# Fourteen split sums a block in place of eight, eight of their low parts made by an accumulating DMA

## The diff under test

Fourteen of the 32 sums are split. Six low parts (chunks 3, 7, 11, 19, 23, 27) are made by VectorE as before. For eight others (2, 6, ..., 30) ScalarE writes the high part, then minus the high part into the buffer of the low part, and GpSimd issues a DMA that adds the whole sum to it; the very last of them is subtracted by VectorE. Chunks 15 and 31, split before, are multiplied whole. W2 is loaded in six parts, the split chunks' part into the ring of sums, where it is split once before the blocks begin; two buffers of the prologue move into the ring too.

```diff
-SPLIT_CHUNKS = range(3, CHUNKS, 4)
+SPLIT_CHUNKS = (3, 7, 11, 19, 23, 27)
+DMA_SPLITS = tuple(range(2, CHUNKS, 4))
+SPLITS = DMA_SPLITS + SPLIT_CHUNKS
+WHOLE = tuple(range(0, CHUNKS, 4)) + tuple(range(1, CHUNKS, 4)) + (15, 31)
 SPLIT_BUFS = 2
 HI_LAG, LO_LAG = 2, 4
+MINUS_LAG, DMA_LOW_LAG = 3, 4
...
+            def dma_low(b, c):
+
+                n = b * len(DMA_SPLITS) + DMA_SPLITS.index(c)
+                if b == blocks - 1 and c == DMA_SPLITS[-1]:
+                    return
+                pool.wait_ge(d_minus_ok, n + 1)
+                pool.dma_start(d_lo[:, n % SPLIT_BUFS, :], sum_slot(c), accum_op=ALU.add).then_inc(d_lo_ok[n % SPLIT_BUFS], 16)
...
                     if c - DMA_RUN in DMA_SUMS and not (first(b) and c == DMA_SUMS[0] + DMA_RUN):
                         pool.wait_ge(dma_sum_ok, (b * len(DMA_SUMS) + DMA_SUMS.index(c - DMA_RUN)) * 16)
+                    if c - DMA_LOW_LAG in DMA_SPLITS:
+                        dma_low(b, c - DMA_LOW_LAG)
+                    elif CHUNKS + c - DMA_LOW_LAG in DMA_SPLITS and not first(b):
+                        dma_low(b - 1, CHUNKS + c - DMA_LOW_LAG)
                     if not IN_DMA_SUM[c]:
                         add(b, c)
...
+            def d_high(b, c):
+                k = DMA_SPLITS.index(c)
+                n = b * len(DMA_SPLITS) + k
+                if k >= SPLIT_BUFS:
+                    await_mix(act, b, DMA_SPLITS[k - SPLIT_BUFS])
+                elif not first(b):
+                    await_mix(act, b - 1, DMA_SPLITS[k - SPLIT_BUFS])
+                await_sum(act, b, c)
+                round_off(d_hi[:, n % SPLIT_BUFS, :], sum_slot(c), d_hi_ok)
+
+            def d_minus_high(b, c):
+                n = b * len(DMA_SPLITS) + DMA_SPLITS.index(c)
+                act.wait_ge(d_hi_ok, n + 1)
+                act.activation(d_lo[:, n % SPLIT_BUFS, :], d_hi[:, n % SPLIT_BUFS, :].bitcast(F32), ACT.Copy, scale=-1.0
+                               ).then_inc(d_minus_ok, 1)
...
+                    if c - HI_LAG in DMA_SPLITS:
+                        d_high(b, c - HI_LAG)
...
+                    if c - MINUS_LAG in DMA_SPLITS:
+                        d_minus_high(b, c - MINUS_LAG)
...
             def mix(b, par, c):
...
+                elif c in DMA_SPLITS:
+                    k = b * len(DMA_SPLITS) + DMA_SPLITS.index(c)
+                    te.wait_ge(d_hi_ok, k + 1)
+                    if b == blocks - 1 and c == DMA_SPLITS[-1]:
+                        te.wait_ge(d_end_lo_ok, 1)
+                    else:
+                        te.wait_ge(d_lo_ok[k % SPLIT_BUFS], (k // SPLIT_BUFS + 1) * 16)
+                    hi, lo = d_hi[:, k % SPLIT_BUFS, :], d_lo[:, k % SPLIT_BUFS, :]
...
+                if c in SPLITS:
+                    w = SPLITS.index(c)
+                    mm = passes(acc[par][:], w2_hi[:, w, :], w2_lo[:, w, :], hi, lo, **ends)
                 else:
-                    mm = te.matmul(acc[par][:], w2_sb[:, c, :], sum_slot(c), **ends)
+                    mm = te.matmul(acc[par][:], w2_sb[:, WHOLE.index(c), :], sum_slot(c), **ends)
```

More of the change, by code:

```diff
@@ L140, in build @@
         w1_lo = sb("w1_lo", [P, CHUNKS, P], F32R)
-        w2_sb = sb("w2_sb", [P, CHUNKS, D])
-        w2_hi = sb("w2_hi", [P, len(SPLIT_CHUNKS), D], F32R)
-        w2_lo = sb("w2_lo", [P, len(SPLIT_CHUNKS), D], F32R)
+        w2_sb = sb("w2_sb", [P, len(WHOLE), D])
+        w2_hi = sb("w2_hi", [P, len(SPLITS), D], F32R)
+        w2_lo = sb("w2_lo", [P, len(SPLITS), D], F32R)
         wa = sb("wa", [P, 3 * D + EXPERTS])
@@ L168, in build @@
         tab_rstd = sb("tab_rstd", [tab_p, tab_tiles])
-        tab_xn = sb("tab_xn", [tab_p, tab_tiles, D])
-        tab_xnT = sb("tab_xnT", [P, tab_tiles, tab_p])
+        tab_xn = ring_flat[0:tab_p, 0:tab_tiles * D].rearrange("p (j d) -> p j d", j=tab_tiles)
+        tab_xnT = ring_flat[:, PART_SLOTS * BLK:PART_SLOTS * BLK + tab_tiles * tab_p].rearrange(
+            "p (j r) -> p j r", j=tab_tiles)
+        w2_raw = ring_flat[:, PART_SLOTS // 2 * BLK:PART_SLOTS // 2 * BLK + len(SPLITS) * D].rearrange(
+            "p (n d) -> p n d", n=len(SPLITS))
         ids = sb("ids", [P, blocks * TILES], I32)
@@ L218, in build @@
         s_lo = sb("s_lo", [P, SPLIT_BUFS, BLK], F32R)
+        d_hi = sb("d_hi", [P, SPLIT_BUFS, BLK], F32R)
+        d_lo = sb("d_lo", [P, SPLIT_BUFS, BLK], F32R)
         z = [ctx.enter_context(nc.psum_tensor(f"z{i}", [P, BLK], F32)) for i in range(ZBUFS)]
@@ L262, in build @@
         dma_sum_ok = sem("dma_sum_ok")
+        d_hi_ok, d_minus_ok, d_end_lo_ok = (sem(n) for n in ("d_hi_ok", "d_minus_ok", "d_end_lo_ok"))
+        d_lo_ok = [sem(f"d_lo_ok_{n}") for n in range(SPLIT_BUFS)]
         w2_hi_ok, w2_lo_ok, s_hi_ok, s_lo_ok = sem("w2_hi_ok"), sem("w2_lo_ok"), sem("s_hi_ok"), sem("s_lo_ok")
@@ L331, in _ @@
                          w1.rearrange("e d f -> d e f")).then_inc(w1_in, 16)
-            sp.dma_start(w2_sb[:], w2.rearrange("e (c f) d -> f (e c) d", f=P)).then_inc(w2_in, 16)
+            w2_v = w2.rearrange("e (c f) d -> f c e d", f=P)
+            each = CHUNKS // EXPERTS
+            for n in (0, 1):
+                sp.dma_start(w2_sb[:, n * EXPERTS:(n + 1) * EXPERTS], w2_v[:, n]).then_inc(w2_in, 16)
+            sp.dma_start(w2_sb[:, 2 * EXPERTS:], w2_v[:, 3, 3::4]).then_inc(w2_in, 16)
+            sp.dma_start(w2_raw[:, 0:EXPERTS], w2_v[:, 2]).then_inc(w2_in, 16)
+            for n in (0, 1):
+                sp.dma_start(w2_raw[:, EXPERTS + 3 * n:EXPERTS + 3 * n + 3], w2_v[:, 3, each * n:each * n + 3]
+                             ).then_inc(w2_in, 16)
             sp.dma_start(ids[:, TILES:], tok_v[:, TILES:]).then_inc(ids_in, 16)
@@ L548, in _ @@
             act.wait_ge(b2_twice_ok, 1)
-            act.wait_ge(w2_in, 16)
-            round_off(w2_hi[:], w2_sb[:, SPLIT_CHUNKS.start:SPLIT_CHUNKS.stop:SPLIT_CHUNKS.step, :], w2_hi_ok)
+            act.wait_ge(w2_in, 6 * 16)
+            round_off(w2_hi[:], w2_raw, w2_hi_ok)
             for k in range(TOPK):
@@ L560, in body @@
                         s_high(b - 1, CHUNKS + c - HI_LAG)
+                    if c - HI_LAG in DMA_SPLITS:
+                        d_high(b, c - HI_LAG)
+                    elif CHUNKS + c - HI_LAG in DMA_SPLITS and not first(b):
+                        d_high(b - 1, CHUNKS + c - HI_LAG)
+                    if c - MINUS_LAG in DMA_SPLITS:
+                        d_minus_high(b, c - MINUS_LAG)
+                    elif CHUNKS + c - MINUS_LAG in DMA_SPLITS and not first(b):
+                        d_minus_high(b - 1, CHUNKS + c - MINUS_LAG)
                     if c == ACT_AT["yT"] and not first(b):
@@ L574, in _ @@
             run_blocks((act, body))
+            d_high(blocks - 1, DMA_SPLITS[-1])
             for c in range(CHUNKS - HI_LAG, CHUNKS):
@@ L759, in _ @@
             w1_low(range(6, EXPERTS))
-            low(w2_lo[:], w2_sb[:, SPLIT_CHUNKS.start:SPLIT_CHUNKS.stop:SPLIT_CHUNKS.step, :], w2_hi[:], w2_hi_ok, 1, w2_lo_ok)
+            low(w2_lo[:], w2_raw, w2_hi[:], w2_hi_ok, 1, w2_lo_ok)
             def body(b, par, rows_left=True, front_left=True):
@@ L795, in _ @@
             run_blocks((dve, body))
+            low(d_lo[:, 1], sum_slot(DMA_SPLITS[-1]), d_hi[:, 1], d_hi_ok, blocks * len(DMA_SPLITS), d_end_lo_ok)
             for c in range(CHUNKS - LO_LAG, CHUNKS):
@@ L887, in mix @@
             def mix(b, par, c):
+                ends = dict(start=c == MIX_ORDER[0], stop=c == MIX_ORDER[-1])
                 if c in SPLIT_CHUNKS:
-                    n = SPLIT_CHUNKS.index(c)
-                    te.wait_ge(s_lo_ok, b * len(SPLIT_CHUNKS) + (n + 1))
+                    k = b * len(SPLIT_CHUNKS) + SPLIT_CHUNKS.index(c)
+                    te.wait_ge(s_lo_ok, k + 1)
+                    hi, lo = s_hi[:, k % SPLIT_BUFS, :], s_lo[:, k % SPLIT_BUFS, :]
+                elif c in DMA_SPLITS:
[6 more added lines that the diff above has]
+                    hi, lo = d_hi[:, k % SPLIT_BUFS, :], d_lo[:, k % SPLIT_BUFS, :]
                 else:
```

## The computation

```python
logits = x @ Wg                       # 8 experts
top_p = top_k(softmax(logits), 2); top_p /= top_p.sum(-1)
for i in range(2):
    w_in = x * top_p[..., i:i+1]
    h = gelu(einsum('btd,edf->ebtf', w_in, W1) + b1)   # all 8 experts, dff 512
    out += einsum('ebtf,efd->btd', h, W2) + b2_sum
```

## Where the time went without the edit

| | |
|---|---|
| median time | 912.83 us |
| profiled execution: time, span | 911.56 us, 909.8 us |
| TensorE (PE) busy | 887.4 us, 98% |
| VectorE (DVE) busy | 831.6 us, 91% |
| ScalarE (ACT) busy | 706.2 us, 78% |
| GpSimd (POOL) busy | 630.5 us, 69% |
| share of PE in the chain that ended last | 95% |
| granted TensorE clock over the span | 0.994 |

### Its profile

One profiled execution on the slowest core, in us unless ns is written; L12 is line 12 of the kernel. 1 busy time (PEld: TensorE's weight loads), 2 busy tenths in 40 slices (PEclk: granted clock), 3 DMA queues, 4 the chain that ended last, 5 costly groups with the idle time before them and its releaser, 6 DMA issues.

```text
span 909.8 us, 10780 instructions
## 1 busy us (share of the span) xinstructions
PE 887.4 (98%) x3486; PEld 603.0 (66%) x3486; DVE 831.6 (91%) x1264; ACT 706.2 (78%) x818; POOL 630.5 (69%) x606
## 2 busy tenths in 40 slices
PE   6699999999999999999999999999999999999998
PEld 4466766667667666766667676666766766676664
DVE  5889989999998999999899998999999899999985
ACT  2568888787878878788787888878787887878884
POOL 3458768786776777577686766778577677746755
PEclk9889999999999999999999999999999999999999
DMA  7844352534525254343535425353452525424351
GB/s 230 179 97 98 73 125 61 129 78 93 104 63 116 66 127 93 70 107 68 128 70 115 103 61 117 68 126 74 94 105 67 125 53 128 92 47 88 68 101 35
DMA packets 42972, 87.32 MB, mean 96 GB/s; under 512 B 11886, under 2 KB 22130, under 8 KB 42915
## 3 DMA queue, kind: packets, MB, share of 16 engines
q0 software_dynamic: 18752, 66.33, 35.6%
q1 hardware_dynamic: 24162, 20.30, 7.7%
HBM read 29.47 MB, written 6.82 MB: 40 GB/s over the span
## 4 chain that ended last, share of the span: by engine, by line
PE 95%; DVE 2%; DMA 1%; POOL 1%; issue 1%; SPq 0%; ACT 0%; POOLq 0%
PE acc L900 36%; PE z L805 13%; PE z L807 13%; PE z L806 13%; PE acc L806 3%; PE acc L807 3%; PE acc L805 3%; PE even L812 2%; PE odd L863 1%; PE odd L847 1%; PE odd L849 1%; PE odd L848 1%; PE even L833 1%; PE odd L812 1%; POOL rows L366 1%; PE odd L833 1%
## 5 line engine op out<-in xcount | busy, mean ns | idle before, releaser
L498 ACT ACTIVATE ring<-ring,cols 128x1024 f32<-128x1024 f32 x512 | 573.6, 1144 | 154.2 <-DVE ring L687 152.4
L687 DVE TENSOR_TENSOR ring<-z,w_raw 128x1024 f32<-128x1024 f32 x512 | 604.3, 1214 | 39.4 <-DMA ring<-ring 16.3
L397 POOL TENSOR_TENSOR ring<-ring 128x512 f32<-128x512 f32 x320 | 445.3, 1434 | 197.3 <-ACT ring L498 109.6
L900 PE MATMUL acc<-ring,w_sb 128*128 128x512 f32 x768 | 391.1, 592 | 0.0
L805 PE MATMUL z<-x_hi,w_hi 128*128 128x512 f32 x512 | 336.4, 657 | 2.6 <-DVE ring L687 2.5
L807 PE MATMUL z<-x_hi,w_lo 128*128 128x512 f32 x512 | 203.1, 397 | 0.0
L806 PE MATMUL z<-x_lo,w_hi 128*128 128x512 f32 x512 | 202.9, 396 | 0.0
L900 PEld LDWEIGHTS acc<-ring,w_sb 128*128 128x128 f32 x768 | 145.0, 189 | 36.1 <-issue 2.6
L805 PEld LDWEIGHTS z<-x_hi,w_hi 128*128 128x128 f32 x512 | 98.0, 191 | 82.1 <-issue 58.4
L806 PEld LDWEIGHTS z<-x_lo,w_hi 128*128 128x128 f32 x512 | 98.2, 192 | 75.4 <-issue 71.8
L599 DVE TENSOR_TENSOR s_lo<-ring,s_hi 128x512 fp32r<-128x512 f32 x128 | 114.4, 894 | 7.8 <-ACT s_hi L462 7.8
(11 more groups left out here) (116 smaller groups left out, 554.8 us busy)
## 6 DMA issues: line engine op xcount, KB each, us to landing
ring<-ring POOLq DMA_DIRECT2D x96, 512.0 KB, 4.6
w_raw<-gate_by_token SPq DMA_DIRECT2D x15, 512.0 KB, 3.6
out_h<-w_raw SPq DMA_DIRECT2D x16, 256.0 KB, 2.3
row_q_k_v_by_id<-ring SPq DMA_DIRECT2D x5, 448.0 KB
w_raw<-in_L_ffn_W SPq DMA_DIRECT2D x1, 2048.0 KB, 8.5
rows<-row_q_k_v_by_id,ids_now POOLq DMA_INDIRECT x60, 4.1
ring<-in_L_tok_pe SPq DMA_DIRECT2D x2, 280.0 KB
row_q_k_v_by_id<-ring SPq DMA_DIRECT2D x5, 52.0 KB
```

The costliest lines, as they stand in the source:

```text
L397: pool.tensor_tensor(sum_slot(c), sum_slot(c), part_slot(c), ALU.add).then_inc(s_ok, 1)
L498: act.activation(both_slots(c), both_slots(c), ACT.Gelu, bias=b1_col[:, c:c + 1]).then_inc(g_ok, 1)
L687: dve.tensor_tensor(both_slots(c), both, gate_all[:, par], ALU.mult).then_inc(zs_ok, 1)
L900: mm = te.matmul(acc[par][:], w2_sb[:, c, :], sum_slot(c), **ends)
```

## On the chip

Change in run time: +19.0%.

The changed kernel takes 1086.78 us (median of four runs, 1078.87 to 1094.1) against 912.73 us beside it. The ratio is 1.1905, with a 95% interval from 1.1862 to 1.1948. The forecast was 905 us, with a range of 894 to 925.

What follows compares the result with a forecast made beforehand. The prediction took TensorE to bound the kernel: 96 more splits at 0.16 us save 15.4 us, giving 897.4 us, and some 8 us of waits for low parts bring it to 905 us, range 894 to 925.

Steps and rivals of the forecast that it cites:

- The saving on TensorE: In TensorE's stream, each split in place of a whole product saves 0.16 us; 96 more save 15.4 us, giving 897.4 us.
- All fit, each with little room: ScalarE's copies (137 us on 706 busy) and GpSimd's issues (116 us on 630) fit in the 897.4 us.
- The late landing: DMA-made low parts land near 458.5 us, TensorE's product is due about 454 us; such waits take some 8 us.
- The way to a slower kernel: TensorE waits for every low part in each block's first 24 chunks: 1.7 us a block, 925 us; slower, chance 0.35.

## Looking back

### Why the prediction was wrong

**The main cause.** Low parts that land too late for TensorE cost 117.7 us of the 174: when TensorE multiplied minus the high part without waiting for the landing (the low part left out, with all copies, issues and transfers kept), the time fell from 1086.8 to 969.1 us. GpSimd's issues and the transfers cost another 60.8 us even where TensorE did not wait for them: without these DMAs the kernel took 908.3 us. Of these 60.8 us, 40.3 us came from the issue's place in the queue alone, as it stood behind the wait for a pair's DMA (the one that adds the sums of two chunks) and not ahead of it. The shares hold in this order of edits; on the whole change, with TensorE still waiting, the issue's place alone gave back 25.0 us.

**The saving on TensorE: the size was too large.** The prediction took 0.16 us for each of 96 more split sums, 15.4 us and 897.4 us in all. Without the low parts' DMAs TensorE was busy 875.9 us in place of 887.4 us, 11.5 us less, and the kernel took 908.3 us, 4.4 us less than the kernel before beside it (912.7 us). In the two profiles 15.4 - 11.5 = 3.9 us were not saved in TensorE's busy time, and its idle time rose from 22.4 to 30.4 us. What ended these idle times was not followed up; ScalarE was busy 89% of that run's span in place of 78%.

**"All fit, each with little room": a step that failed.** The prediction added the new issues to GpSimd's busy time, compared the sum with the span and put their cost at nothing; it was 60.8 us. Busy share was not the limit: with the issues in it, GpSimd is busy 68% in the slow kernel (735.8 us against 630.5 us). In every timeline it takes its instructions in the order of its program, and one stretch of that is a loop: pair DMA issued, landed, waited for, addition, next pair DMA. Before, a turn with no other wait in it took 5.99 us for four chunks (GpSimd's timeline in the kernel before; L392 issues a pair's DMA, L397 adds):

```profile
425.82 0.87 POOL L392 DMA_DIRECT2D ring<-ring  x1
...
430.59 1.28 POOL L397 TENSOR_TENSOR ring<-ring 128x512 f32<-128x512 f32 x1 [2.45 <-DMA ring<-ring]
431.81 0.88 POOL L392 DMA_DIRECT2D ring<-ring  x1
```

That was just under the 6.08 us that TensorE needed for them without the next block's front part, its gather, attention, norm and gates (four chunks at 1.56 us, the distance between two unsplit products in the trace before, less 0.16 us for one split). The new issue behind the wait made a turn 7.03 us, in the run without TensorE's wait for the landing, where TensorE needed 5.92 us. These turns are typical: of those with no other wait, 33 in the trace before have a median of 5.95 us (5.80 to 7.14), and 50 in that run one of 7.00 us. The front part's matmuls fall in some of these turns too, so the two times alone do not show that the loop set the pace. TensorE's own waits show that it was held up: its weight loads for split products stood idle 48.1 us in that run (no releaser named), 11.1 us with the issue ahead of the wait and 4.6 us without these DMAs. With the issue ahead a turn was 6.23 us, and the time 928.9 us. The last 20.6 us, from there to the 908.3 us without these DMAs, were not split between issues and transfers.

The Trainium skill's page "Perfetto Trace Analysis", section "DMA Instruction — SWDGE (GPSIMD)", says that the profiled end of a DMA instruction on GpSimd is the end of generating descriptors and not of moving data. The trace agrees: the issues took 0.97 us on GpSimd, and the data landed 3.3 us after the issue. Both had to be placed in the schedule, the first in GpSimd's queue and the second before the product.

**The late landing: the mechanism was right, the size was off, and this is the term that failed most.** The prediction read from the trace that a low part issued behind the wait at 454.64 us would land near 458.5 us for a product due at 454 us, and took 8 us for it in the whole kernel; it measured 117.7 us. It priced the lateness as most of a lead given up, without saying how often that is paid. It recurs: the profile lists 61 waits among the 127 low parts made by a DMA, up to 3.4 us long. The waits read as a circle, which no run took apart: TensorE has no lead any more, VectorE starves behind it (its waits for `z` grew from 8.0 to 151.0 us), GpSimd waits for ScalarE's copy (107.0 us), and the next low part is late too.

**The clock made the waits dearer.** Its mean fell from 0.994 to 0.937. Against the run without these DMAs, with the same 3582 matmuls, TensorE was busy 939.8 - 875.9 = 63.9 us longer and idle 111.9 us longer. Part of that busy time is the lower clock: matmuls behind a wait of 3.29 us followed at 0.43 us in place of 0.23 us, at a granted clock of 0.50, though behind 31 of the 61 waits the granted clock stayed at 1.00. The Trainium skill's page "TensorE: Matmul & The Clock Gate", section "HAM oscillation — how this bites in real kernels", describes a kernel whose waits for DMAs return with every tile and throttle the clock each time. The trace agrees in part: here some of the returning waits did so, not each; with the waits for the landing gone the clock was 0.995.

**The way to a slower kernel.** The prediction named it, waits for every low part that leave `z` without lead, but priced it at 1.7 us a block. The waits for landings alone cost 117.7 / 16 = 7.4 us a block, and against the sum of 897.4 us the kernel lost (1086.8 - 897.4) / 16 = 11.8 us a block, with GpSimd's loop in it, which no rival of the prediction had.

**Does room cure it?** Mostly. With the products three places later, in three buffers, the whole change took 989.4 us; with the issue ahead of the wait alone 1061.8 us; with both 950.7 us, still 4% slower than before.

### What to carry to other kernels

Before work moves to an engine with idle time, write down the loops that pass through it, with waits and DMA landings, and compare one turn with what the bottleneck needs for the same work: here a turn of 5.99 us against 6.08 us of work left no room for an issue of 0.9 us, whatever the busy share said. An operand that comes by DMA needs its product behind issue plus landing plus the lag of the issuing engine; here 61 waits, some four a block, took TensorE's lead and part of its clock. An issue does best where its engine would wait anyway: the same issues and transfers cost 40.3 us less there.

### What was not expected of the hardware

GpSimd's own additions seem to take longer with more DMA issues among them: 1434 ns on average before, 1555 ns in the kernel after, 1656 ns in the run without TensorE's wait for the landing and 1400 ns without these DMAs. The pairs' issues rose from 911 to 1166 ns in the kernel after. For issues and the additions beside them the trace shows overlap and no slower work. An addition with idle time before it took 1.29 us at the median before and after, and 1.28 us in the run without TensorE's wait. One that follows an issue is recorded from before the issue's end (the issue at 425.82 us ends at 426.69 us, the next addition starts at 426.42 us and takes 1.59 us), and the kernel after has 162 such additions in place of 68. Counted from the end of the addition ahead, a pair's issue took 0.84 us before and 0.83 us after.
